# 8-wide cross attention: two PSUM banks for the scores of the maxima, four for the transposed scores, and mask rows ahead of a GpSimd wait

**Trace summary.** The page is one execution under the profiler, slowest core; times in us unless marked ns, Lnnn a source line. Parts: engine busy times, 40 slices in busy tenths (PEclk is TensorE's granted clock), DMA queues, the critical chain, the costliest instruction groups (busy, mean ns, idle before and its releaser), DMA issues.

```text
span 2228.7 us, 38752 instructions
## 1 busy us (share of the span) xinstructions
PE 2079.6 (93%) x14912; PEld 1474.9 (66%) x14912; DVE 1304.0 (59%) x2373; ACT 1188.6 (53%) x3220; POOL 394.7 (18%) x305
## 2 busy tenths in 40 slices
PE   6899998999899999999999988999999985999998
PEld 4666665565677777777765666666666664666665
DVE  5676761342677777777742666767713645667651
ACT  2466664561666666666643624565640720665664
POOL 5000000131222212211001650101000751001000
PEclk9999998999999999999999988999989987999999
DMA  4425322001000000000001034343200023243310
GB/s 112 104 61 113 71 52 90 1 1 31 21 22 11 22 11 21 12 22 1 1 1 50 1 72 106 75 103 80 51 1 33 1 65 68 62 103 81 82 31 8
DMA packets 28614, 103.43 MB, mean 46 GB/s; under 512 B 11083, under 2 KB 11919, under 8 KB 28047
## 3 DMA queue, kind: packets, MB, share of 16 engines
q1 hardware_dynamic: 27919, 100.72, 19.5%
q0 software_dynamic: 512, 0.23, 0.1%
HBM read 33.34 MB, written 0.41 MB: 15 GB/s over the span
## 4 chain that ended last, share of the span: by engine, by line
PE 76%; DVE 9%; ACT 6%; DMA 3%; issue 3%; SPq 2%; POOL 1%; ACTq 0%; DVEq 0%; POOLq 0%
PE PS L577 10%; PE PS L305 10%; PE PS L1085 9%; PE PS L1103 9%; PE PS L620 9%; PE PS L1070 6%; PE PS L486 5%; DVE mx L678 4%; PE PS L329 3%; ACT PT L643 3%; PE PS L516 3%; PE PS L496 3%; PE PS L795 2%; PE PS L815 1%; DMA Qbd<-nmTl 1%
## 5 line engine op out<-in xcount | busy, mean ns | idle before, releaser
L678 DVE TENSOR_REDUCE mx<-PS 128x1 f32<-128x482 f32 (+1 forms) x936 | 560.0, 648 | 245.5 <-PE PS L486 192.2
L643 ACT ACTIVATE PT<-PS 128x400 f32<-128x400 f32 (+1 forms) x1152 | 500.8, 516 | 297.8 <-PE PS L577 297.6
L577 PE MATMUL PS<-Qbd,Kcat 128*128 128x400 f32 (+1 forms) x1152 | 404.6, 391 | 19.3 <-ACT PT L643 16.0
L486 PE MATMUL PS<-Kcat,Qbd 128*128 128x482 f32 (+1 forms) x864 | 370.0, 445 | 41.5 <-POOL Qbd L693 19.5
L577 PEld LDWEIGHTS PS<-Qbd,Kcat 128*128 128x128 f32 (+1 forms) x1152 | 213.7, 187 | 158.2 <-ACT PT L643 118.6
L1158 DVE TENSOR_REDUCE mx<-PS 128x1 f32<-128x482 f32 (+3 forms) x312 | 205.2, 658 | 151.7 <-PE PS L1085 151.0
L1126 ACT ACTIVATE P<-PS,shift 128x482 f32<-128x482 f32 (+1 forms) x288 | 189.6, 659 | 75.5 <-DVE shift L1162 75.5
L620 PE MATMUL PS<-PT,Vaug 128*32 128x200 f32 (+1 forms) x4608 | 228.1, 339 | 0.0
L1133 ACT ACTIVATE Ph<-PS 128x512 fp32r<-128x512 f32 (+4 forms) x312 | 179.1, 577 | 85.7 <-PE PS L1070 84.2
L486 PEld LDWEIGHTS PS<-Kcat,Qbd 128*128 128x128 f32 x864 | 165.5, 196 | 86.8 <-issue 31.0
L1167 DVE TENSOR_TENSOR Pl<-PS,Ph 128x512 fp32r<-128x512 f32 (+4 forms) x312 | 205.3, 660 | 10.2 <-ACT Ph L1133 9.5
(11 more groups left out here) (156 smaller groups left out, 2789.5 us busy)
## 6 DMA issues: line engine op xcount, KB each, us to landing
Kcat<-kh SPq DMA_DIRECT2D x192, 180.5 KB, 3.9
Kcat<-kl SPq DMA_DIRECT2D x96, 180.5 KB, 5.2
ctxT<-in_ctxT SPq DMA_DIRECT2D x24, 541.5 KB, 4.5
Kleft<-kh SPq DMA_DIRECT2D x192, 45.1 KB
raw<-in_ctxN SPq DMA_DIRECT2D x8, 576.0 KB, 3.7
Kleft<-kl SPq DMA_DIRECT2D x96, 45.1 KB
raw<-in_ctxT SPq DMA_DIRECT2D x8, 541.5 KB, 4.2
WF<-in_wf SPq DMA_DIRECT2D x1, 4096.0 KB, 13.5
```

What stands on the lines that cost most here:

```text
L486: last = pe.matmul(out, Qbd[r][:, t // 3, q0:q0 + 128], Kcat[r][:, t // 3, part], start=True, stop=True)
L577: pe.matmul(PS[0:TC[c], 4 + k % 3, 0:GQ], Kcat[po][:, g, TO[c]:TO[c] + TC[c]], Qbd[po][:, g, :], start=True, stop=True).then_inc(sem("st8" ...
L643: act.activation(pt_of(c)[0:TC[c], GQ * g:GQ * (g + 1)], PS[0:TC[c], 4 + k % 3, 0:GQ], ACT.Exp, scale=S8).then_inc(sem("exp8"), 1)
L678: dve.tensor_reduce(mx8[0:rows, u // 3, u % 3:u % 3 + 1], PS[0:rows, u % 3, 0:MC[u % 3]], AX.X, ALU.max).then_inc(sem("max_read8"), 1)
```

**Timings so far.**

| what | value |
|---|---|
| median of 3 runs | 2223.57 us |
| the profiled execution: time, span | 2230.58 us, 2228.7 us |
| granted TensorE clock, mean | 0.959 |
| busy TensorE, VectorE, ScalarE, GpSimd | 2079.6, 1304.0, 1188.6, 394.7 us |
| maxima of the units, L678 | x936, 560.0 us busy, 245.5 us idle before them |
| exponentials of the transposed scores, L643 | x1152, 500.8 us busy, 297.8 us idle before them |
| step i = 5 of the first attention, 227 to 265 us: TensorE, VectorE, ScalarE busy | 37.13, 26.74, 23.86 of 38.00 us |
| first two steps of the third attention, 1834 to 1856 us: TensorE busy, granted clock | 4.34 of 22.00 us, 0.63 |

**Computes.**

```python
def mha(q, k, v):                       # 16 heads, D_HEAD = 8
    q = q.reshape(B, Sq, 16, 8).transpose(0, 2, 1, 3)
    k = k.reshape(B, Skv, 16, 8).transpose(0, 2, 1, 3)
    v = v.reshape(B, Skv, 16, 8).transpose(0, 2, 1, 3)
    scores = jnp.einsum('bhqd,bhkd->bhqk', q, k) / math.sqrt(8)
    # layer 3 only: scores = where(enc_mask[:, None, None, :], -inf, scores)
    attn = jax.nn.softmax(scores, axis=-1)
    return jnp.einsum('bhqk,bhkd->bhqd', attn, v)   # then the output projection, and + x
```

**Change tried.** The units use two banks (parity of a running count) in place of three, and each waits for the maximum of the unit two before it in place of three. The transposed scores use four banks (2, 4, 5, 6) in place of three and wait for the exponential of the tile four before; in the last step, i = 8, they keep banks 4, 5, 6 and the old wait, since bank 2 then holds the output projection. On GpSimd, the mask DMAs of the third attention now stand ahead of the wait for the gathered left queries and of the instruction that builds Qleft.

```diff
+        def max_bank(u, g):
+            return (UNITS * g + u) % 2
+
+        def st_bank(k, i):
+            return 4 + k % 3 if i == B else (2, 4, 5, 6)[k % 4]
+
         def pe_unit8(pe, n, u, g, r, first, second):
             t, k = u // 3, u % 3
-            wait(pe, "max_read8", g, u - 2)
+            bank = max_bank(u, g)
+            wait(pe, "max_read8", g, u - 1)
             if first:
-                warm(pe, u % 3, 14 if u == 0 else 1)
+                warm(pe, bank, 14 if u == 0 else 1)
             if second and u % 2:
-                warm(pe, u % 3, 1)
+                warm(pe, bank, 1)
...
-            out = PS[0:tile_rows(t), u % 3, 0:MC[k]]
+            out = PS[0:tile_rows(t), bank, 0:MC[k]]
...
                     for k in st_of(s):
                         c, g = k // 4, k % 4
-                        wait(pe, "exp8", go, k - 2)
-                        pe.matmul(PS[0:TC[c], 4 + k % 3, 0:GQ], Kcat[po][:, g, TO[c]:TO[c] + TC[c]],
+                        wait(pe, "exp8", go, k - (2 if i == B else 3))
+                        pe.matmul(PS[0:TC[c], st_bank(k, i), 0:GQ], Kcat[po][:, g, TO[c]:TO[c] + TC[c]],
                                   Qbd[po][:, g, :], start=True, stop=True).then_inc(sem("st8"), 1)
...
-                        act.activation(pt_of(c)[0:TC[c], GQ * g:GQ * (g + 1)], PS[0:TC[c], 4 + k % 3, 0:GQ],
+                        act.activation(pt_of(c)[0:TC[c], GQ * g:GQ * (g + 1)], PS[0:TC[c], st_bank(k, i), 0:GQ],
                                        ACT.Exp, scale=S8).then_inc(sem("exp8"), 1)
...
-                    dve.tensor_reduce(mx8[0:rows, u // 3, u % 3:u % 3 + 1], PS[0:rows, u % 3, 0:MC[u % 3]], AX.X,
+                    dve.tensor_reduce(mx8[0:rows, u // 3, u % 3:u % 3 + 1], PS[0:rows, max_bank(u, g), 0:MC[u % 3]], AX.X,
                                       ALU.max).then_inc(sem("max_read8"), 1)
...
                                        mask4.unsqueeze(2).broadcast_to([128, 4, S]), ALU.mult)\
                         .then_inc(sem("qbd_built"), 1)
-                if i == -1:
-                    pool.wait_ge(sem("qleft_in"), 16 * 13 * (n + 1))
-                    settle(pool)
-                pool.tensor_tensor(Qleft[pp][0:99, :].rearrange("p (g e) -> p g e", g=4),
-                                   qleft[0:99, i + 1, :].unsqueeze(1).broadcast_to([99, 4, 16]),
-                                   mask4[0:99, :].unsqueeze(2).broadcast_to([99, 4, 16]), ALU.mult)\
-                    .then_inc(sem("qbd_built"), 1)
                 if n == 2:
                     if not isinstance(i, int) or i >= 0:
                         pool.wait_ge(sem("mask_loaded"), 32 * (i + 1))
...
                     pool.dma_start(Kleft[(i + 1) % 2][98:99, :], cmask_d[bass.ds(i + 1, 1), 0, :].bitcast(U8))\
                         .then_inc(sem("mask_loaded"), 16)
+                if i == -1:
+                    pool.wait_ge(sem("qleft_in"), 16 * 13 * (n + 1))
+                    settle(pool)
+                pool.tensor_tensor(Qleft[pp][0:99, :].rearrange("p (g e) -> p g e", g=4),
+                                   qleft[0:99, i + 1, :].unsqueeze(1).broadcast_to([99, 4, 16]),
+                                   mask4[0:99, :].unsqueeze(2).broadcast_to([99, 4, 16]), ALU.mult)\
+                    .then_inc(sem("qbd_built"), 1)
```

**Outcome.** Run time went up by 1.9%.

The changed kernel takes 2267.70 us (median of 4 runs, 2265.53 to 2270.52) against 2225.62 us for the kernel before beside it. The ratio is 1.019, 95% interval [1.017, 1.0211]: 42 us slower. The forecast was 2231 us, in a range of 2204 to 2256.

What follows compares the result with a forecast made beforehand. In a full pipeline step of 38 us TensorE feeds VectorE and ScalarE, which keep nearly the same pace. Terms -14 + 15 + 12 - 6 = +7 us gave 2231 us, range 2204 to 2256 us.

Steps and rivals of the forecast that it cites:

- the direction: Whole kernel: slower, 2231 us; chances 0.33 faster, 0.18 within 0.3%, 0.49 slower.
- Two banks in the full steps: Value blocks in full steps: two buffered maxima do not cover one; 0.2 us on 6 blocks in 21 steps, 15 us net.
- ScalarE's pace would hide 10 of the 25 us: Full steps: of 25 us of two-bank stalls at value blocks, 10 us may hide behind ScalarE's pace.
- Two banks in the steps without output: Three steps without output: one bank goes round in 1.45 us against 1.2 for two reductions, 12 us lost in all.
- the way by which they would all be hidden and the kernel be faster: Full steps: ScalarE's pace hides all two-bank stalls, kernel 2215 us; faster was given 0.33.
- Mask rows: Start of the third attention: mask rows issued earlier let TensorE start near 1841 rather than 1855.0, 14 us saved, once.
- Fourth bank: Transposed scores: TensorE passes ScalarE's backlog before key and value projections, 0.3 us in 21 steps, 6 us back.

**Why the direction was right and the size wrong.**

The main cause of the 42 us is the step from three PSUM banks to two for the maxima. Alone it made the kernel 73 us slower (2223.06 to 2296.41 us). The mask rows alone made it 15.5 us faster (2207.52 us). The rest, 2296.41 - 15.5 - 2267.70 = 13 us, is what the fourth bank for the transposed scores gave back, if the parts add up; it was not run by itself. The forecast was 2231 us with a range of 2204 to 2256; the direction was right, the size was not.

- **Two banks in the full steps, forecast 25 us, less 10 us hidden: 15 us net. This is the term that failed.** It was built from the value blocks alone (32 small matmuls that hold TensorE for about 1.5 us): two buffered maxima of 0.6 us do not cover one, so 0.2 us for each of 6 blocks in 21 steps. With only this part of the change, a full step of the first two attentions took 41.6 us against 38.3, 3.2 us more; summed over all steps behind the start-up, the three attentions took 57 us more. What the forecast left out is VectorE's other work in its program order. Four times in a step it waits 0.4 us or more for ScalarE's copy of a quarter of the keys and subtracts for 0.53 us before it reads the next maximum. With three banks TensorE puts a unit into the third bank meanwhile. With two it stands: in the changed kernel, behind the first and the second of the four subtractions, a weight load waited 1.23 us and its matmul 0.86 and 0.85 us, each time with a value block behind it. With the four subtractions, and the waits ahead of them, taken out of both kernels, the changed kernel's step fell from 40.84 to 38.97 us while the kernel before stayed at 38.3: the difference of 2.5 us shrank to 0.65. So about 1.9 of 2.5 us hangs on the key subtractions meeting two banks. All of it lies in the first 12 of a step's 39 maxima, which took 12.2 us before, 14.1 with two banks, and 12.2 without the subtractions in both kernels.
- **The rest of that term.** The other 27 maxima of a step took 26.1 us before and 27.4 with the two banks alone, 1.3 us more. In 21 steps that is 28 us, about the 25 us that the forecast had for the value blocks before it took anything off; which waits make up the 1.3 us was not tried.
- **That ScalarE's pace would hide 10 of the 25 us.** Something of the kind happened, and it was not what failed. With the two banks alone, waits of TensorE's weight loads on maxima rose from 0.3 to 7.0 us in a full step and those on exponentials fell from 4.9 to 1.4: 6.7 us of new waits less 3.5 of old ones is the 3.2 us by which the step grew. By this count about half of the new waits took the place of old ones. The new waits were too many for that to be enough, and the way by which they would all be hidden and the kernel be faster did not come about.
- **Two banks in the steps without output, forecast 12 us.** The mechanism was right, the match in size is in part luck. The three attentions lost 12 us from the first unit to the first full step with the two banks alone and 12.4 with the whole change. The round of one bank (warm-up, unit, reduction, two hand-overs) was put at 1.45 us against 1.2; ahead of the key subtractions it took 1.43 against 1.14 (2.85 and 2.27 us for four units). But 0.25 us for every two of 39 units is 4.9 us and not about 4, so the forecast's own figures give 15 us. Counted by maxima, the first nine units of the attentions lost 4.5 us, which the forecast did not price, and the 39 behind them lost 7.7, as part of their loss came back at a wait for the DMAs of the keys (in the first attention 4.27 us before and 2.18 with the two banks alone). The key subtractions have no visible part in this term: from the first to the 49th maximum the changed kernel took 13.7 us more than the kernel before in the three attentions, and 14.3 more with the subtractions taken out of both.
- **Mask rows, forecast 14 us saved.** Measured 15.5 us by themselves, of which TensorE's gap gives 12.7: it fell from 17.6 to 4.9 us there, and to 6.2 us in the changed kernel. Issue to start took 5 to 6 us and not the 2.9 us of before: the mask DMAs now run while the DMAs of the left keys are being issued. Whether that is what slows them was not tried. The rest of the 15.5 us is not explained.
- **Fourth bank, forecast 6 us given back.** About 13 us, and 0.7 us in a full step (41.56 to 40.84). The sign was right; it was undersized by half. The gain came where TensorE makes the values of the next batch, which is one of the places that the forecast named: from the 22nd to the 28th maximum of a step 7.7 us became 7.0.
- **The direction.** Slower was given 0.49 and it came out slower, by 42 us where the terms of the forecast came to 7. The upper bound was 12 us too low because the full steps were priced as if VectorE did nothing between maxima.

Moving the key subtractions two units later was meant to show the same and could not: it made the kernel before 31 us slower, since each key projection waits for the subtraction of the one ahead of it (TensorE waited 0.9 us for them in a step). The changed kernel gained 9 us from the same move. The 0.65 us that stay between the bank plans when the subtractions are gone lie in the other 27 maxima of a step and are what the fourth bank leaves of the 1.3 us; in the changed kernel's full step TensorE also waits 0.39 and 0.26 us for maxima near the end.

The Trainium skill, Perfetto Trace Analysis, section Optimization Strategy, says that the same gap coming back on the engine that should be saturated can mean too few PSUM buffers for the next tile. The trace agrees: TensorE's waits of 0.86 and 0.85 us for a maximum each follow a key subtraction in the same step of the changed kernel, the steps repeat within 0.1 us of each other, and with three banks TensorE's matmuls had no such wait in a full step.

**What to carry to other kernels.**

Size a set of rotating buffers by the longest time in which its reader does something else, not by the reader's mean pace. Before taking a bank away, list all that the reading engine does in program order between two reads, with what each item waits for: here 0.4 us or more of waiting and 0.5 us of subtraction, four times a step, cost nothing with three banks and 1.9 us a step with two. A change with several parts is priced part by part; here one good part (15.5 us) hid inside a change that lost 42.

**What was not expected of the hardware.**

Nothing that the runs show needs a new rule of the chip. The surprise was how sharply one schedule reacts: the same 0.53 us instruction with the wait ahead of it, four times in a step, cost 0.0 us a step with three banks (38.31 against 38.32) and 1.9 us with two (40.84 against 38.97).
